# Adaptive-norm transformer layer on one core: order of the weight loads, place of the sign transposes and of the gate arithmetic

### What is the reference?

```
mod = silu(c) @ wmod                  -> sa, ca, ga, sb, cb, gb
ga, gb = sign(g) * max(|g|, 0.25)      (the two gates)
h = layernorm(x) * (1 + ca) + sa
x = x + ga * attention(h)              16 heads of 64, 4 heads of k and v, rotary, softmax
h = layernorm(x) * (1 + cb) + sb
x = x + gb * ffn(h)                    weights alpha * sign(w1), alpha * sign(w2), exact gelu
```

### What does the change do?

- Wkv is loaded ahead of Wq, each with a semaphore of its own, and bo gets one too.
- ACT copies `ident_r` and `select` first, then the k and v columns of `w_hi`, then the transposed c, then the q columns of `w_hi`.
- DVE makes `w_lo` in the same two pieces; the clearing of `neg_max` moves behind `mod_shifts`. PE waits for the second piece before `qkv`(0,0).
- The first gate moves to the end of slot 0 of step -1, the second gate and the alphas to the end of slot 4 of step 15.
- ACT takes the signs at the end of slot 2 of step -1, into `probs[1]`. PE transposes them at the end of slot 7, into `o_ps`, and ACT copies them at the start of step 0, ahead of that step's units.
- PE's wait for `s1t` and `s2t` moves to the first product with v of step 0.

```diff
-SIGNS_AT = 4
+SIGNS_AT, SECOND_GATE_AT = 2, 4
@@ sync
             sp.dma_start(wmod_sb, wmod).then_inc(wmod_in, 16)
+            sp.dma_start(w_all[:, INNER:WIDE], wkv).then_inc(wkv_in, 16)
             sp.dma_start(w_all[:, 0:INNER], wq).then_inc(wq_in, 16)
-            sp.dma_start(w_all[:, INNER:WIDE], wkv).then_inc(wq_in, 16)
...
@@ scalar
-            act.wait_ge(wq_in, 32)
-            act.activation(w_hi[:, :], w_all[:, :], ACT.Copy).then_inc(w_hi_ready, 1)
+            act.wait_ge(ident_ready, 1)
+            act.activation(ident_r[:, :], ident[:, :], ACT.Copy).then_inc(ident_r_ready, 1)
+            for half in range(2):
+                act.activation(select[32 * half:32 * half + 32, :, :],
+                               ident[0:32, 0:PAIRS].unsqueeze(2).broadcast_to([32, PAIRS, DH]), ACT.Copy).then_inc(select_ready, 1)
+            act.wait_ge(wkv_in, 16)
+            act.activation(w_hi[:, INNER:WIDE], w_all[:, INNER:WIDE], ACT.Copy).then_inc(w_hi_ready, 1)
             act.wait_ge(c_t_ps, 1)
             act.activation(c_t[:, :], o_ps[0][:, 0:B], ACT.Copy).then_inc(c_t_ready, 1)
+            act.wait_ge(wq_in, 16)
+            act.activation(w_hi[:, 0:INNER], w_all[:, 0:INNER], ACT.Copy).then_inc(w_hi_ready, 1)
             act.wait_ge(mod_shifts, 1)
-
-            act.wait_ge(ident_ready, 1)
-            act.activation(ident_r[:, :], ident[:, :], ACT.Copy).then_inc(ident_r_ready, 1)
...
             def signs():
 
-                for half in range(2):
-                    act.activation(select[32 * half:32 * half + 32, :, :],
-                                   ident[0:32, 0:PAIRS].unsqueeze(2).broadcast_to([32, PAIRS, DH]), ACT.Copy).then_inc(select_ready, 1)
-                act.wait_ge(mod_steps, 8)
                 act.wait_ge(ffw_in, 32)
                 act.activation(sign1[:, :, :], w1_sb[:, :, :], ACT.Sign).then_inc(signs_ready, 1)
                 act.activation(sign2[:, :], w2_sb[:, :], ACT.Sign).then_inc(signs_ready, 1)
+
+            def signs_transposed():
+
                 act.wait_ge(sign_ps, 1)
-                act.activation(s1t[:, :, :], score_ps[0][:, :].rearrange("p (k f) -> p k f", k=KF), ACT.Copy).then_inc(signs_t_ready, 1)
-                act.activation(s2t[:, :, :], score_ps[1][:, :].rearrange("p (k f) -> p k f", k=KF), ACT.Copy).then_inc(signs_t_ready, 1)
+                act.activation(s1t[:, :, :], o_ps[0][:, :].rearrange("p (k f) -> p k f", k=KF), ACT.Copy).then_inc(signs_t_ready, 1)
+                act.activation(s2t[:, :, :], o_ps[1][:, :].rearrange("p (k f) -> p k f", k=KF), ACT.Copy).then_inc(signs_t_ready, 1)
...
             def step(st):
+                if st.number == 0:
+                    signs_transposed()
...
@@ vector
-            dve.wait_ge(w_hi_ready, 1)
-            dve.tensor_tensor(w_lo[:, :], w_all[:, :], w_hi[:, :].bitcast(F32), ALU.subtract).then_inc(w_lo_ready, 1)
-            dve.wait_ge(w_lo_ready, 1)
-            dve.memset(w_all[:, 2 * FF:WIDE], 0.0).then_inc(neg_max_zero, 1)
+            for n, cols in enumerate((slice(INNER, WIDE), slice(0, INNER))):
+                dve.wait_ge(w_hi_ready, n + 1)
+                dve.tensor_tensor(w_lo[:, cols], w_all[:, cols], w_hi[:, cols].bitcast(F32), ALU.subtract).then_inc(w_lo_ready, 1)
...
             ins.then_inc(mod_shifts, 1)
+            dve.wait_ge(w_lo_ready, 1)
+            dve.memset(w_all[:, 2 * FF:WIDE], 0.0).then_inc(neg_max_zero, 1)
...
-                    if st.number == -1 and s == SIGNS_AT:
-                        gates()
+                    if st.number == -1 and s == 0:
+                        gate(0)
+                    if st.number == B - 1 and s == SECOND_GATE_AT:
+                        gate(1)
                         alphas()
...
@@ tensor
+                    if st.number == -1 and (ch, n) == QKV_ORDER[2]:
+                        pe.wait_ge(w_lo_ready, 2)
...
                 if part == 0:
+                    if st.number == 0 and s == 1:
+                        pe.wait_ge(signs_t_ready, 2)
...
-                    pe.transpose(score_ps[0][:, k * P:(k + 1) * P], sign1[:, k, :], ident[:, :])
+                    pe.transpose(o_ps[0][:, k * P:(k + 1) * P], sign1[:, k, :], ident[:, :])
...
-                    pe.wait_ge(signs_t_ready, 2)
...
-                    if st.number == -1 and s == SIGNS_AT:
+                    if st.number == -1 and s == PAIRS - 1:
                         signs()
```

More of the change, by code:

```diff
@@ L340, in adaln_layer @@
         wmod_sb, c_sb, c_silu = start_sb[:, 0:6 * D], start_sb[0:B, 6 * D:7 * D], start_sb[0:B, 7 * D:8 * D]
-        sign1 = probs[0][:, 0, :, :].rearrange("p h (k d) -> p (h k) d", k=2)
-        sign2 = probs[0][:, 1, :, :].rearrange("p h i -> p (h i)")
+        sign1 = probs[1][:, 0, :, :].rearrange("p h (k d) -> p (h k) d", k=2)
+        sign2 = probs[1][:, 1, :, :].rearrange("p h i -> p (h i)")
         s2t = w_all[:, 0:FF].rearrange("p (k f) -> p k f", k=KF)
@@ L361, in ff1_half @@
             return unit_ps[(2 * n + k // 2) % 3][:, k % 2 * N:(k % 2 + 1) * N]
-        x0_in, x_in, wq_in, wo_in, rope_in = sem("x0_in"), sem("x_in"), sem("wq_in"), sem("wo_in"), sem("rope_in")
-        c_in, wmod_in, ffw_in, bias_in = sem("c_in"), sem("wmod_in"), sem("ffw_in"), sem("bias_in")
+        x0_in, x_in, wkv_in, wq_in, wo_in, rope_in = (
+            sem("x0_in"), sem("x_in"), sem("wkv_in"), sem("wq_in"), sem("wo_in"), sem("rope_in"))
+        c_in, wmod_in, ffw_in, bo_in, bias_in = sem("c_in"), sem("wmod_in"), sem("ffw_in"), sem("bo_in"), sem("bias_in")
         consts_ready, ident_zero, ident_ready = sem("consts_ready"), sem("ident_zero"), sem("ident_ready")
@@ L405, in _ @@
             sp.dma_start(wmod_sb, wmod).then_inc(wmod_in, 16)
+            sp.dma_start(w_all[:, INNER:WIDE], wkv).then_inc(wkv_in, 16)
             sp.dma_start(w_all[:, 0:INNER], wq).then_inc(wq_in, 16)
-            sp.dma_start(w_all[:, INNER:WIDE], wkv).then_inc(wq_in, 16)
             sp.dma_start(cos_sb[:, :, :], cos.rearrange("(c p) d -> p c d", p=P)).then_inc(rope_in, 16)
             sp.dma_start(sin_sb[:, :, :], sin.rearrange("(c p) d -> p c d", p=P)).then_inc(rope_in, 16)
-            sp.dma_start(bo_sb[:, :], bo.rearrange("(p o) -> p o", o=1)).then_inc(bias_in, 16)
+            sp.dma_start(bo_sb[:, :], bo.rearrange("(p o) -> p o", o=1)).then_inc(bo_in, 16)
             sp.dma_start(b2_sb[:, :], b2.rearrange("(p o) -> p o", o=1)).then_inc(bias_in, 16)
@@ L615, in signs @@
                 act.activation(sign2[:, :], w2_sb[:, :], ACT.Sign).then_inc(signs_ready, 1)
+            def signs_transposed():
                 act.wait_ge(sign_ps, 1)
-                act.activation(s1t[:, :, :], score_ps[0][:, :].rearrange("p (k f) -> p k f", k=KF), ACT.Copy).then_inc(signs_t_ready, 1)
-                act.activation(s2t[:, :, :], score_ps[1][:, :].rearrange("p (k f) -> p k f", k=KF), ACT.Copy).then_inc(signs_t_ready, 1)
+                act.activation(s1t[:, :, :], o_ps[0][:, :].rearrange("p (k f) -> p k f", k=KF), ACT.Copy).then_inc(signs_t_ready, 1)
+                act.activation(s2t[:, :, :], o_ps[1][:, :].rearrange("p (k f) -> p k f", k=KF), ACT.Copy).then_inc(signs_t_ready, 1)
             def mlp_step(st):
                 if st.number == 0:
+                    act.wait_ge(mod_steps, 8)
                     act.wait_ge(alpha_ready, 1)
@@ L669, in step @@
                         signs()
+                    if st.number == 0 and s == PAIRS - 1:
+                        act.wait_ge(mod_steps, 4)
                     mlp_step_beside(st, s, mlp_step)
@@ L784, in reciprocals, with gate @@
                                   ALU.subtract).then_inc(recip_lo_ready, 1)
-            def gates():
-                dve.wait_ge(bias_in, 16 * (2 + KF))
-                for n, k in enumerate((2, 5)):
+            def gate(n):
+                if n == 0:
+                    dve.wait_ge(bo_in, 16)
+                else:
+                    dve.wait_ge(bias_in, 16 * (1 + KF))
+                for k in (2, 5)[n:n + 1]:
                     dve.tensor_scalar(gate_sign[:, :], mod[:, k, :], 0.0, 2.0, ALU.is_ge, ALU.mult)
@@ L1009, in signs @@
                 for k in range(KF):
-                    pe.transpose(score_ps[0][:, k * P:(k + 1) * P], sign1[:, k, :], ident[:, :])
+                    pe.transpose(o_ps[0][:, k * P:(k + 1) * P], sign1[:, k, :], ident[:, :])
                 for k in range(KF):
-                    ins = pe.transpose(score_ps[1][:, k * P:(k + 1) * P], sign2[:, k * P:(k + 1) * P], ident[:, :])
+                    ins = pe.transpose(o_ps[1][:, k * P:(k + 1) * P], sign2[:, k * P:(k + 1) * P], ident[:, :])
                 ins.then_inc(sign_ps, 1)
```

### What does the profiler show before the change?

The page is one execution under the profiler, slowest core; times in us unless marked ns, Lnnn a source line. Parts: engine busy times, 40 slices in busy tenths (PEclk is TensorE's granted clock), DMA queues, the critical chain, the costliest instruction groups (busy, mean ns, idle before and its releaser), DMA issues.

```text
span 707.1 us, 13528 instructions
## 1 busy us (share of the span) xinstructions
PE 670.1 (95%) x3733; PEld 521.9 (74%) x3733; DVE 514.5 (73%) x1195; ACT 552.0 (78%) x1148; POOL 430.5 (61%) x397
## 2 busy tenths in 40 slices
PE   3489999999999999999999999999999999998897
PEld 2366777777778787877777777878787878776786
DVE  5546787877777777777787877777777777658853
ACT  2558787878878787878887878888788978768676
POOL 0447685776767685857675867767675858542110
PEclk9679999999999999999999999999999999999999
DMA  8011111111011111020111111111111120210111
GB/s 235 18 30 31 34 32 33 32 34 32 17 32 32 32 31 32 16 46 17 32 31 32 31 32 32 21 29 30 32 31 32 20 44 19 42 23 2 39 38 45
DMA packets 31580, 24.75 MB, mean 35 GB/s; under 512 B 16688, under 2 KB 26944, under 8 KB 31552
## 3 DMA queue, kind: packets, MB, share of 16 engines
q1 hardware_dynamic: 31552, 24.40, 16.3%
HBM read 4.47 MB, written 2.10 MB: 9 GB/s over the span
## 4 chain that ended last, share of the span: by engine, by line
PE 89%; ACT 3%; DVE 3%; POOL 2%; issue 2%; DMA 1%; SPq 0%; POOLq 0%; DVEq 0%
PE o_ps L1001 15%; PE o_ps L991 11%; PE unit_ps L939 9%; PE score_ps L974 9%; PE score_ps L976 8%; PE unit_ps L928 8%; PE unit_ps L955 8%; PE o_ps L1058 4%; PE unit_ps L913 3%; PE unit_ps L914 3%; PE unit_ps L915 3%; PE unit_ps L949 2%; PE unit_ps L943 2%; PE unit_ps L1035 1%; PE unit_ps L1036 1%
## 5 line engine op out<-in xcount | busy, mean ns | idle before, releaser
L520 POOL TENSOR_TENSOR probs_lo<-probs,probs_hi 128x512 fp32r<-128x512 f32 x160 | 202.5, 1286 | 68.9 <-ACT probs_hi L655 68.7
L761 DVE TENSOR_REDUCE w_all<-unit_ps 128x2 f32<-128x512 f32 x256 | 166.1, 686 | 52.9 <-PE unit_ps L939 51.4
L506 POOL TENSOR_TENSOR rot_sum<-rot_a,rot_b 128x512 f32<-128x512 f32 (+1 forms) x96 | 104.8, 1098 | 106.9 <-DVE rot_b L753 106.6
L652 ACT ACTIVATE probs<-score_ps 128x512 f32<-128x512 f32 x256 | 150.8, 590 | 21.4 <-PE score_ps L976 19.0
L510 POOL TENSOR_TENSOR qk_rot<-rot_sum,qk_rot 128x512 fp32r<-128x512 f32 (+1 forms) x96 | 105.3, 1104 | 36.1 <-ACT qk_rot L604 36.1
L939 PEld LDWEIGHTS unit_ps<-k_hi,q_hilo 128*128 128x128 f32 x512 | 88.8, 191 | 42.3 <-issue 18.1
L939 PE MATMUL unit_ps<-k_hi,q_hilo 128*128 128x256 f32 x512 | 118.0, 318 | 1.8 <-ACT q_hilo L586 1.4
L974 PE MATMUL score_ps<-q_hilo,k_hi 128*128 128x512 f32 x256 | 113.7, 444 | 1.6 <-DMA q_him<-neg_max_t 1.6
L928 PEld LDWEIGHTS unit_ps<-ident_r,qk_rot 128*128 128x128 f32 x640 | 102.4, 194 | 16.6 <-issue 4.2
L928 PE MATMUL unit_ps<-ident_r,qk_rot 128*128 128x128 f32 x640 | 110.2, 264 | 4.2 <-POOL qk_rot L510 3.8
L766 DVE TENSOR_TENSOR o_t<-o_un,unit_ps 64x256 f32<-64x256 f32 x248 | 103.5, 417 | 4.4
(11 more groups left out here) (119 smaller groups left out, 1124.2 us busy)
## 6 DMA issues: line engine op xcount, KB each, us to landing
q_him<-q_hilo SPq DMA_DIRECT2D x64, 256.0 KB
out_x<-w_all SPq DMA_DIRECT2D x16, 128.0 KB, 1.8
xa<-in_L_attn_x SPq DMA_DIRECT2D x3, 640.0 KB, 7.8
q_him<-neg_max_t SPq DMA_DIRECT2D x64, 4.0 KB
w_all<-in_L_attn_Wq SPq DMA_DIRECT2D x1, 512.0 KB, 4.5
w_sb<-in_L_ffn_w SPq DMA_DIRECT2D x2, 256.0 KB, 3.4
wo_sb<-in_L_attn_Wo SPq DMA_DIRECT2D x1, 512.0 KB, 7.1
sums<-o_un SPq DMA_DIRECT2D x32, 8.0 KB, 2.0
```

Source lines behind the costliest of these rows:

```text
L506: pool.tensor_tensor(total, rot_a[k % 2][:, 0:heads, :], rot_b[k % 2][:, 0:heads, :], ALU.add).then_inc(rot_summed, 1)
L520: pool.tensor_tensor(probs_lo[s % 2][:, jc, :, :], probs[s % 2][:, jc, :, :], probs_hi[s % 2][:, jc, :, :].bitcast(F32), ALU.subtract).the ...
L652: ins = act.activation(probs[s % 2][:, jc, :, :].rearrange("p h i -> p (h i)"), score_ps[jc][:, :], ACT.Exp, scale=SCALE)
L761: dve.tensor_reduce(neg_max[u[1] // 4][:, first:first + C], ps[:, :].rearrange("p (c j) -> p c j", c=C), AX.X, ALU.max, negate=True).then_ ...
```

### How fast was the old version?

| | us |
|---|---|
| median of 3 runs | 708.02 |
| lowest and highest | 707.71, 708.21 |
| the profiled execution's own time | 708.89 |
| its span, first to last instruction | 707.1 |

### What did the forecast say?

PE was taken to bound the middle of the run, a chain of waits the first 50 us. Gains 2.36 + 6.22 + 1.5 = 10.1 us; from 708.89 less a surplus of 0.87, forecast 698.0, range 696.6 to 700.8.

### Faster or slower?

The edit saved 1.1% of the run time.

| | before | after |
|---|---|---|
| median of 4 runs | 708.12 | 700.63 |
| the profiled execution's own time | 708.89 | 700.25 |
| its span | 707.1 | 698.5 |

The ratio is 0.9885, with a 95% interval of 0.9872 to 0.9899: 7.5 us off the median, 8.6 off the span. One disturbed execution of the changed kernel (1665.31) counts in the median of the table but not in the ratio; the other three lie at 700.07, 700.25 and 701.01, with a median of 700.25.

A forecast was written before the change was run, and what follows sets the result against it.

The forecast's parts named there:

- Part 1: Start of the kernel: new load order and earlier small ACT copies bring the first projection to 12.5, gaining 2.36 us.
- Part 2: Slot 4 of step -1: with signs and gates gone, the fifth projection's rot_a follows xn at 26.05, gaining 6.22 us.
- its three passes took 1.3 us: PE's passes of qkv(0,1), from transposes' end at 33.27 to rot_a at 34.60; used to have them end at 25.95.
- Part 3: Sign transposes at the end of slot 7 and ACT's copies before the first exponential: nothing forecast, 1.1 as the other end.
- Part 4: PE's clock rises between 30.7 and 32.5, ahead of step 0, which then runs at full clock: 1.5 us gained.
- The 4.2 and 6.0 us of two rows: Two profiled stretches of gapless PE work before the clock rose; added to 26.5 to forecast a rise between 30.7 and 32.5.
- The bound of 3.0: Most the clock could gain: step 0's 6.0 us at half clock become 3.0 of PE work.
- Part 5: Step 15: second gate and alphas fit in DVE's 3.54 us wait for the sums; cost nothing, without that cover 2.5 us.
- the first rival: Around the first scores the clock comes late or falls again, leaving a quarter of its gain: 700.3, chance 0.18.
- the copy of Wkv's columns started early: Answers a rival at the start: Wkv lands no sooner, 1.15 us lost, 699.2, chance 0.08.
- ACT made up its copies: Answers a rival in step 0: ACT does not make up its 1.1 us of copies, 700.5, chance 0.08.
- The slower rival: Clock stays at 1.2 GHz far into step 0; 10 us of full-clock work at half reaches 709.5, chance 0.02.

The follow-up runs named there:

- e1: Kernel before with only the start of the change (load order, order of ACT's copies, w_hi and w_lo in two pieces); signs, gates, alphas stay in slot 4: 706.55.
- e2: Changed kernel with Wq loaded ahead of Wkv again and w_hi in one copy, the transposed c still copied ahead of it: 700.56, ratio 0.9893.
- e7: Changed kernel with the signs, their transposes and copies all back at the end of slot 4 of step -1: 704.98, ratio 0.9943.
- e3: Changed kernel with the second gate and the alphas back at the end of slot 4 of step -1: 703.27, ratio 0.9930.
- e5: Changed kernel with 31 extra matmuls whose results nobody reads, in PE's waits of step -1, to keep PE busy: 699.15, ratio 0.9871.
- e6: Changed kernel with sign transposes and copies at the end of slot 4 of step -1, plus 30 extra unread matmuls in step -1: 701.08, ratio 0.9896.
- e4: Changed kernel with the sign transposes and ACT's copies of them at the end of slot 4 of step -1: 700.46, ratio 0.9891.
- e8: Changed kernel with only 4 extra unread matmuls, behind slot 4 of step -1: 700.66, ratio 0.9886.
- e9: The changed kernel itself measured once more, on one chip beside e10: 701.13, ratio 0.9895.
- e11: e6 with 11 extra unread matmuls behind slot 7 of step -1 instead of 3, so step 0 starts later: 702.43, ratio 0.9913.
- e10: The kernel of e5 measured once more, on one chip beside the changed kernel: 700.90, ratio 0.9894.

### Why was the prediction right, and where it was 2.6 us off?

**Part 1, the start: right.** 2.36 us forecast, 2.23 measured, and e1 shows it alone. `w_lo` and `mod` were close, as forecast: `w_lo` ended at 10.26, and e2, where it ended later, lost 0.7 us. The first gate, the clearing of `neg_max` and the fills of `select` cost nothing.

**Part 2, signs and gates: right mechanism, 0.4 us too much.** 6.22 forecast; 34.60 - 26.52 - 2.23 = 5.85 measured. The step "its three passes took 1.3 us" is the one that failed. It counts from 33.27, the shown end of the last transposes, but the shown duration of a matmul overlaps the next one, and the first pass had started at 32.93 (timeline of the kernel before):

```profile
32.93 0.78 PE L913 MATMUL unit_ps<-w_hi,h_hi 128*128 128x512 f32 x1
```

From there to `rot_a` at 34.60 it is 1.67 us, and after it is 1.69, from 24.83 to 26.52. So `rot_a` waits for PE instead of following `xn`. e7, e1 and e3 divide the part in the traces, and not in one way only: 5.9 us the signs and 0.8 the gates, or 3.6 the signs and 3.1 the second gate, by the order of the moves.

**The chain behind it: a term that was missing, 0.34 us.** I moved all that follows by the same 8.6 us. Before, PE ran at full clock from 35.5 to 39; after, the same units ran at half, and from the fifth to the sixth `rot_a` it took 6.45 us instead of 6.11. The first scores came at 35.46, a gain of 7.79 instead of 8.6. With the clock at full speed all along (e5) they come 0.65 us sooner.

**Part 3, the transposes: right.** Nothing was forecast; from the first scores to the point e5 and e6 differ by 0.01 us. At half clock they cost something, though less than the 1.13 of part 3: in e3 the first scores moved by 2.74 us and `rot_a` by 2.21, so some 0.5. ACT made up its 1.1 us: the first exponential comes at 37.60, a gain of 6.9 against 7.8 for the first scores, and at the point the gain is 8.95.

**Part 4, the clock: right mechanism, size and moment off.** I forecast the rise between 30.7 and 32.5; it came at 33.2, 6.6 us after PE had begun to work almost without a gap, still ahead of the transposes. The 4.2 and 6.0 us of two rows were no bounds: in e7 6.58 us of such work brought no rise. From the first scores to the point the gain is 31.61 - 30.45 = 1.16 us, where I took 1.5 and bounded it by 3.0. e5, with the clock up all along, has 31.61 - 30.18 = 1.43 as the whole worth of those six slow microseconds. The bound of 3.0 was PE's alone; that DVE's maxima and the wait of `s`5 for `qt`3's copy take the rest is argued from their waits, and no run takes them away. The rule of the Trainium skill ("TensorE: Matmul & The Clock Gate", PE-mode transpose), by which transposes would not count, did not decide anything: in e4 the stretch from 23.0 to 26.0 held the eight transposes and the first passes of the fifth projection, and the clock rose at its end; in e8, with four ordinary matmuls in the transposes' place, it rose at 26.8. So the traces speak against the rule for these transposes.

**Part 5, the last step: right**, with 0.76 us of the wait left.

**The sum.** Between the profiled executions 10.1 us were forecast and 8.64 came (708.89 to 700.25). Of the 1.46 that are missing, 1.15 stand at the point already (8.95), in the terms above; the other 0.3 are between the point and the end, and e9 shows half of that as scatter. The rest is in how I went from the profiled execution to the median. The profiled execution of before lies 0.77 over its median of 708.12; I took 0.87 off for such a surplus and left the gain whole. That of after is the median of the three undisturbed ones. So 8.64 us become 7.87, and the last 0.38 is the disturbed execution, which lifts the median of four to 700.63. A surplus of an execution may lie in the very stretch that a change removes, and then it goes with it. That it did so here is not shown, as only one execution of the kernel before has a trace.

So the time lies in the range by a small margin, and by luck in part. Parts 1 and 2, the chain behind them and part 4 all came out smaller than forecast, none larger, and 7.49 us is the low bound of my own sum (7.5). The range reached to 700.8 for the sake of rivals whose numbers (700.3 to 700.6) are nearly the measured time, but whose mechanisms the trace does not show: the time alone could not have told them from the forecast. Three small slips of the prediction change nothing: the upper bound of the gain, 11.6, gives 696.4 and not the 696.6 of the range, the last subtraction uses 10.0 where the sum is 10.1, and a quarter of the clock's gain makes the first rival 700.2 and not 700.3.

The rivals: the clock came 0.7 us later than forecast but ahead of the first scores, and did not fall; the copy of Wkv's columns started early (5.8); ACT made up its copies. The slower rival had nothing for it.

### What carries over to other kernels?

Before a loop that one engine bounds, a prologue is worth reading instruction by instruction: an engine that runs in order holds up a small copy behind a large one (1.5 us here) and a projection behind work whose result is wanted at the end of the kernel (4 to 6 us). Where two pieces of such work stand beside each other, moving one shows little until the other goes, too. Time a group of matmuls from the start of its first one, as a shown end overlaps what follows. When work leaves a gap, ask for each engine what it does at the clock it will then have. Slow-clock time of TensorE is a bound for a gain, not the gain: doing six such microseconds at full speed could have saved 3.0, and saved 1.4, since other engines set the pace beside it.

### What did the runs show of the hardware that was not expected?

The clock's moment is worth as much as many edits. In kernels that differ by a few instructions of the prologue the last rise to 2.4 GHz came at 33.2 (after), 42.0 (e3), 39.6 (e4), 37.0 (e8) and 46.4 us (e7), and the very same thin stretch of PE's work, 1.79 of 3.40 us busy, lost the clock in e6 (1.4 to 1.7 us) and kept it in e11, which reached it 1.1 us later. e6's edits lie 600 us before that stretch, but no run shows that they decide it: one and the same kernel, e10, has three executions with a mean granted clock of 1.0 and three with 0.995, 3.3 us longer. So a difference of one or two microseconds between two kernels is to be looked for in the granted clock first, at both ends of the trace.
